# Own rows in two transfers, the layer norm block by block, ten more zero products, and new engine orders in a fused attention and expert kernel

**Profile.** The page is one execution under the profiler, slowest core; times in us unless marked ns, Lnnn a source line. Parts: engine busy times, 40 slices in busy tenths (PEclk is TensorE's granted clock), DMA queues, the critical chain, the costliest instruction groups (busy, mean ns, idle before and its releaser), DMA issues.

```text
span 110.1 us, 2503 instructions; the slowest of 8 cores (107.1 to 110.1 us)
## 1 busy us (share of the span) xinstructions
PE 95.0 (86%) x732; PEld 85.2 (77%) x732; DVE 71.4 (65%) x125; ACT 61.7 (56%) x97; POOL 56.5 (51%) x53
## 2 busy tenths in 40 slices
PE   1930599916999999899999999999999999999980
PEld 1920399916998999799989689998976689996970
DVE  4046868699977989998899993633635802662221
ACT  5014258874569335799655589969783034782310
POOL 5009444992265998007999557999139100002600
PEclk9998559999599999999999999999999999999998
DMA  0989986723430140029932533000000000000002
GB/s 5 170 277 359 303 281 201 257 35 121 155 134 0 15 137 0 0 18 317 410 122 79 206 142 150 0 0 3 0 6 0 0 0 6 0 0 0 0 6 95
DMA packets 4476, 11.04 MB, mean 100 GB/s; under 512 B 496, under 2 KB 880, under 8 KB 4464
## 3 DMA queue, kind: packets, MB, share of 16 engines
q1 hardware_dynamic: 4464, 10.88, 31.0%
HBM read 10.62 MB, written 0.26 MB: 99 GB/s over the span
## 4 chain that ended last, share of the span: by engine, by line
PE 77%; DMA 7%; issue 5%; DVE 5%; ACT 3%; SPq 1%; DVEq 0%; ACTq 0%
PE ffn L630 29%; PE acc L605 17%; PE ring L724 8%; PE ring L733 7%; PE ring L743 7%; DMA xs<-x 7%; PE ring L713 3%; PE ring L676 3%; DVE xn L483 2%; DVE wgt L517 1%; ACT probs L440 1%; PE ring L752 1%; ACT e_hi L384 1%; PE ring L646 1%; PE ring L695 0%
## 5 line engine op out<-in xcount | busy, mean ns | idle before, releaser
L283 POOL TENSOR_TENSOR hid<-gu,wb 128x512 f32<-128x512 f32 x9 | 11.7, 1304 | 28.2 <-DVE gu L586 23.7
L270 POOL TENSOR_TENSOR e_lo<-raw,e_hi 128x768 fp32r<-128x768 f32 x13 | 23.8, 1841 | 0.1
L384 ACT ACTIVATE e_hi<-raw 128x768 fp32r<-128x768 f32 x24 | 19.9, 841 | 4.7 <-PE acc L605 3.8
L554 DVE TENSOR_REDUCE qa<-ring 128x2 fp32r<-128x1024 f32 x16 | 19.3, 1222 | 4.3 <-PE ring L724 4.0
L630 PE MATMUL ffn<-x_hi,e_hi 128*128 128x256 f32 x96 | 20.3, 294 | 0.0
L630 PE MATMUL ffn<-x_hi,e_lo 128*128 128x256 f32 x96 | 19.8, 289 | 0.0
L630 PE MATMUL ffn<-x_lo,e_hi 128*128 128x256 f32 x96 | 19.7, 287 | 0.0
L440 ACT ACTIVATE probs<-ring 128x1024 f32<-128x1024 f32 x16 | 16.1, 1021 | 3.3 <-PE ring L733 3.2
L630 PEld LDWEIGHTS ffn<-x_hi,e_hi 128*128 128x128 f32 x96 | 16.3, 197 | 1.2
L630 PEld LDWEIGHTS ffn<-x_hi,e_lo 128*128 128x128 f32 x96 | 15.4, 197 | 0.0
L630 PEld LDWEIGHTS ffn<-x_lo,e_hi 128*128 128x128 f32 x96 | 15.2, 195 | 0.0
(11 more groups left out here) (102 smaller groups left out, 141.6 us busy)
## 6 DMA issues: line engine op xcount, KB each, us to landing
raw<-experts SPq DMA_DIRECT2D x24, 384.0 KB, 4.3
xs<-x SPq DMA_DIRECT2D x2, 256.0 KB, 6.4
w_raw<-w_proj SPq DMA_DIRECT2D x1, 320.0 KB, 6.2
wo_raw<-w_out SPq DMA_DIRECT2D x1, 256.0 KB, 9.9
out<-xs SPq DMA_DIRECT2D x2, 128.0 KB, 1.8
cs<-cos_sin SPq DMA_DIRECT2D x1, 64.0 KB, 7.5
```

The source lines that it names most:

```text
L270: on.tensor_tensor(e_lo[:, k % SLOTS, :], raw[:, k % RAWS, :], e_hi[:, k % SLOTS, :].bitcast(F32), ALU.subtract).then_inc(done, 1)
L283: on.tensor_tensor(hid[:, j % 2], gu[:, j % GBUF], weights, ALU.mult).then_inc(done, 1)
L384: nc.scalar.activation(e_hi[:, k % SLOTS, :], raw[:, k % RAWS, :], ACT.Copy).then_inc(hi_done, 1)
L554: nc.vector.tensor_reduce(qa[:, b, head:head + 2, M_AT].bitcast(F32R), scores, AX.X, ALU.max, negate=True).then_inc(ring_by_dve, 1)
```

**Timings so far.**

| | before |
|---|---|
| time, median of 3 runs (lowest to highest) | 111.32 us (109.99 to 112.3) |
| profiled execution: its time | 111.75 us |
| span of its slowest core (others 107.1 to 108.5) | 110.1 us |
| mean granted TensorE clock of that core | 0.949 |
| TensorE matmul busy | 95.0 us (86%) |
| VectorE busy | 71.4 us (65%) |
| ScalarE busy | 61.7 us (56%) |
| GpSimd busy | 56.5 us (51%) |
| own and other rows, 256 KB each, issue to landing | 6.4 us |

**Task.**

```python
xn = layernorm(x)                                    # over the last axis
# attention: 16 heads of 16, one shared key and value head
q, k, v = split(xn @ w_attn)                         # 256 + 16 + 16 columns
q, k = rope(q), rope(k)
a = softmax(q @ k.T * 16 ** -0.5) @ v                # per head, over the 512 rows
# experts: 32 of them, the 8 best per token
w = softmax(xn @ gate_kernel)                        # 32 columns
w = top8(w) / sum(top8(w))
f = sum_e w[e] * ((silu(xn @ gate_proj[e]) * (xn @ up_proj[e])) @ down_proj[e])   # 256 -> 96 -> 256
out = x + a @ w_out + f
```

**Patch.** The own rows come in two transfers, one per block, each with its own semaphore. The statistics, mean and `rstd` of the own rows are taken per block (`LN_BLOCKS`), those of the other two blocks together as before. The low part of w_proj (`w_lo`) follows both own `rstd` steps on GpSimd, and the low parts of pieces 0 and 4 move from GpSimd to VectorE. ScalarE takes the high part of piece 0 ahead of that of w_proj. TensorE runs ten more zero products once the first block of rows has landed. The routing weights are made in two steps, the subtraction first and the reciprocal and scaling later. The lists of all engines are in a new order, and some of the steps `lo`, `hid` and `h_lo` move between VectorE and GpSimd. The diff, with the lists cut to their front and to the end of TensorE's:

```diff
@@ -43,7 +43,8 @@
 RINGS = 2
 FBANKS = 3
 GBUF, HBUF = 3, 3
-WARM = 18
+WARM = (18, 10)
+LN_BLOCKS = ((0, 1), (1, 2), (2, 4))
 QPARTS = (slice(0, QH), slice(QH, H))
 FIXED = 8
 SCALE = HD ** -0.5
@@ -52,52 +53,54 @@
 
 
 STEPS = {
-    "sp": [("x",), ("w",), ("load", 0), ("x_other",), ("load", 1), ("cs",), ("load", 2), ("load", 3), ("load", 4),
-           ("load", 5), ("wo",), ("load", 6), ("load", 7), ("load", 8), ("load", 9), ("load", 10), ("load", 11),
-           ("load", 12), ("load", 13), ("load", 14), ("load", 15), ("load", 16), ("load", 17), ("load", 18), ("load", 19),
-           ("load", 20), ("load", 21), ("load", 22), ("load", 23)],
-    "pe": [("warm",), ("xT", 0), ("xT", 1), ("proj", 0), ("proj", 1), ("gate", 0), ("xT_other",), ("up", 0), ("gate", 1),
-           ("kvo",), ("wq",), ("up", 1), ("gate", 2), ("kT",), ("up", 2), ("T1", 0), ("gate", 3), ("S", 0, 1),
-           ("S", 0, 0), ("down", 0), ("down", 1), ("S", 0, 2), ("up", 3), ("down", 2), ("S", 0, 3), ("down", 3),
...
-           ("up", 10), ("oT", 0), ("sT", 3, 1), ("gate", 11), ("out", 0), ("sT", 3, 3), ("up", 11), ("PV", 3),
-           ("down", 19), ("turn", 1), ("down", 20), ("down", 21), ("oT", 1), ("down", 22), ("down", 23), ("out", 1)],
-    "act": [("w_hi",), ("hi", 0), ("x_hi", 0), ("x_hi", 1), ("hi", 1), ("hi", 2), ("take", "proj", 0), ("hi", 3),
-           ("take", "proj", 1), ("tanh", 0), ("x_other",), ("router_exp", 0), ("hi", 5), ("router_exp", 1), ("hi", 4),
-           ("tanh", 1), ("hi", 6), ("take", "kvo"), ("hi", 7), ("take", "wq"), ("wo_hi",), ("q_hi", 0), ("hi", 8),
-           ("hi", 9), ("tanh", 2), ("take", "kT"), ("take", "T1", 0), ("h_hi", 0), ("hi", 11), ("tanh", 3), ("h_hi", 1),
...
-    "dve": [("stats", 0), ("stats", 1), ("mean", 0), ("xn", 0), ("xn", 1), ("stats", 2), ("x_lo", 0), ("stats", 3),
-           ("x_lo", 1), ("mean", 1), ("lo", 1), ("xn_other",), ("lo", 2), ("lo", 3), ("logits",), ("sg", 0), ("gu", 0),
-           ("chosen",), ("weights",), ("sg", 1), ("rope_k",), ("rope_q_sum", 0), ("rope_k_sum",), ("lo", 5), ("k_parts",),
-           ("q_lo", 0), ("shuffle", 5), ("shuffle", 0), ("shuffle", 1), ("gu", 1), ("shuffle", 3), ("sg", 2),
-           ("shuffle", 4), ("shuffle", 7), ("shuffle", 6), ("shuffle", 2), ("gu", 2), ("max", 0, 1), ("sg", 3),
...
-    "pool": [("rstd", 0), ("w_lo",), ("lo", 0), ("rstd", 1), ("rope_q", 0), ("rope_q", 1), ("lo", 4), ("v",), ("lo", 6),
-           ("hid", 0), ("hid", 1), ("h_lo", 0), ("lo", 7), ("h_lo", 1), ("lo", 9), ("hid", 2), ("wo_lo",), ("hid", 4),
-           ("lo", 13), ("lo", 15), ("h_lo", 4), ("lo", 14), ("lo", 18), ("hid", 5), ("h_lo", 5), ("h_lo", 6), ("hid", 7),
...
+    "sp": [("x", 0), ("x", 1), ("w",), ("load", 0), ("x_other",), ("load", 1), ("cs",), ("load", 2), ("load", 3),
+           ("load", 4), ("load", 5), ("wo",), ("load", 6), ("load", 7), ("load", 8), ("load", 9), ("load", 10),
+           ("load", 11), ("load", 12), ("load", 13), ("load", 14), ("load", 15), ("load", 16), ("load", 17), ("load", 18),
+           ("load", 19), ("load", 20), ("load", 21), ("load", 22), ("load", 23)],
+    "pe": [("warm", 0), ("warm", 1), ("xT", 0), ("xT", 1), ("proj", 0), ("proj", 1), ("gate", 0), ("xT_other",),
+           ("up", 0), ("kvo",), ("gate", 1), ("up", 1), ("T1", 0), ("wq",), ("gate", 2), ("kT",), ("up", 2), ("S", 0, 3),
+           ("S", 0, 0), ("gate", 3), ("S", 0, 1), ("down", 0), ("T1", 1), ("down", 1), ("S", 0, 2), ("down", 2),
+           ("S", 1, 1), ("down", 3), ("Tm", 0), ("up", 3), ("T1", 2), ("S", 1, 2), ("gate", 4), ("S", 2, 2), ("sT", 0, 0),
+           ("up", 4), ("sT", 0, 1), ("S", 1, 3), ("gate", 5), ("down", 4), ("sT", 0, 3), ("up", 5), ("S", 1, 0),
...
+           ("down", 15), ("sT", 3, 2), ("gate", 10), ("sT", 3, 0), ("up", 10), ("sT", 2, 1), ("turn", 0), ("gate", 11),
+           ("down", 16), ("sT", 3, 1), ("down", 17), ("oT", 0), ("up", 11), ("PV", 3), ("PV", 2), ("out", 0),
+           ("down", 18), ("turn", 1), ("down", 19), ("down", 20), ("oT", 1), ("down", 21), ("down", 22), ("out", 1),
+           ("down", 23)],
+    "act": [("hi", 0), ("w_hi",), ("x_hi", 0), ("x_hi", 1), ("hi", 1), ("hi", 2), ("take", "proj", 0), ("take", "proj", 1),
+           ("hi", 3), ("hi", 4), ("x_other",), ("router_exp", 0), ("router_exp", 1), ("tanh", 0), ("q_hi", 0),
+           ("take", "kvo"), ("tanh", 1), ("hi", 6), ("hi", 8), ("take", "wq"), ("take", "T1", 0), ("q_hi", 1),
+           ("take", "kT"), ("h_hi", 0), ("tanh", 2), ("h_hi", 1), ("hi", 5), ("hi", 7), ("take", "T1", 1), ("hi", 9),
+           ("take", "Tm", 0), ("hi", 10), ("take", "T1", 2), ("tanh", 3), ("h_hi", 2), ("wo_hi",), ("exp", 0, 0),
...
+    "dve": [("stats", 0), ("mean", 0), ("stats", 1), ("mean", 1), ("xn", 0), ("xn", 1), ("stats", 2), ("stats", 3),
+           ("x_lo", 0), ("mean", 2), ("x_lo", 1), ("lo", 0), ("lo", 1), ("lo", 2), ("xn_other",), ("logits",), ("lo", 3),
+           ("rope_q_sum", 0), ("lo", 4), ("sg", 0), ("chosen",), ("gu", 0), ("rope_k",), ("weights", 0), ("rope_k_sum",),
+           ("q_lo", 0), ("weights", 1), ("rope_q_sum", 1), ("k_parts",), ("sg", 1), ("shuffle", 1), ("shuffle", 0),
+           ("gu", 1), ("hid", 0), ("hid", 1), ("q_lo", 1), ("max", 0, 3), ("max", 0, 0), ("max", 0, 1), ("sg", 2),
+           ("max", 0, 2), ("shuffle", 2), ("max", 1, 1), ("gu", 2), ("hid", 2), ("max", 1, 2), ("sg", 3), ("max", 2, 2),
+           ("shuffle", 5), ("gu", 3), ("sg", 4), ("max", 1, 3), ("shuffle", 3), ("lo", 12), ("gu", 4), ("sg", 5),
...
+    "pool": [("rstd", 0), ("rstd", 1), ("w_lo",), ("rstd", 2), ("rope_q", 0), ("rope_q", 1), ("lo", 6), ("h_lo", 0),
+           ("h_lo", 1), ("lo", 5), ("lo", 7), ("lo", 9), ("v",), ("lo", 10), ("lo", 8), ("h_lo", 2), ("hid", 3),
+           ("hid", 4), ("h_lo", 3), ("hid", 5), ("wo_lo",), ("lo", 15), ("h_lo", 5), ("lo", 14), ("lo", 17), ("lo", 19),
+           ("h_lo", 7), ("hid", 8), ("h_lo", 8)],
 }
 
 
@@ -192,7 +195,8 @@
         ffn = [psum(f"ffn{i}") for i in range(FBANKS)]
         acc = psum("acc")
 
-        zero_done, own_in, other_in, w_in, wo_in, cs_in, out_done = sems("zero_done own_in other_in w_in wo_in cs_in out_done")
+        zero_done, other_in, w_in, wo_in, cs_in, out_done = sems("zero_done other_in w_in wo_in cs_in out_done")
+        own_in = sems(" ".join(f"own_in{b}" for b in range(OB)))
         raw_in = sems(" ".join(f"raw_in{i}" for i in range(RAWS)))
         fixed, bn_done, mv_done, veps_done, rstd_done, xn_done, xT_full, xhi_done = sems(
             "fixed bn_done mv_done veps_done rstd_done xn_done xT_full xhi_done")
@@ -296,7 +300,8 @@
         def _(sp):
             for name, *at in STEPS["sp"]:
                 if name == "x":
-                    sp.dma_start(xs[:, 0:OB, :], x[:, 0:OB, :]).then_inc(own_in, 16)
+                    b = at[0]
+                    sp.dma_start(xs[:, b, :], x[:, b, :]).then_inc(own_in[b], 16)
                 elif name == "x_other":
                     sp.dma_start(xs[:, OB:KB, :], x[:, OB:KB, :]).then_inc(other_in, 16)
                 elif name == "cs":
@@ -330,7 +335,7 @@
 
             for name, *at in STEPS["pool"]:
                 if name == "rstd":
-                    blocks = slice(2 * at[0], 2 * at[0] + 2)
+                    blocks = slice(*LN_BLOCKS[at[0]])
                     pool.wait_ge(veps_done, at[0] + 1)
                     pool.wait_ge(fixed, 1)
                     nc.gpsimd.tensor_tensor(rstd[:, blocks], veps[:, blocks], mhalf[:, blocks], ALU.pow).then_inc(rstd_done, 1)
@@ -467,10 +472,10 @@
             for name, *at in STEPS["dve"]:
                 if name == "stats":
                     k = at[0]
-                    dve.wait_ge(own_in if k < OB else other_in, 16)
+                    dve.wait_ge(own_in[k] if k < OB else other_in, 16)
                     nc.vector.bn_stats(bn[:, k, :], xs[:, k, :]).then_inc(bn_done, 1)
                 elif name == "mean":
-                    first, end = 2 * at[0], 2 * at[0] + 2
+                    first, end = LN_BLOCKS[at[0]]
                     for k in range(first, end):
                         dve.wait_ge(bn_done, k + 1)
                         nc.vector.bn_aggr(mv[:, k, :], bn[:, k, :]).then_inc(mv_done, 1)
@@ -479,7 +484,7 @@
                 elif name in ("xn", "xn_other"):
                     blocks = range(OB, KB) if name == "xn_other" else at
                     for k in blocks:
-                        dve.wait_ge(rstd_done, k // 2 + 1)
+                        dve.wait_ge(rstd_done, min(k, OB) + 1)
                         nc.vector.tensor_scalar(xn[:, k, :], xs[:, k, :], mv[:, k, 0:1], rstd[:, k:k + 1], ALU.subtract,
                                                 ALU.mult).then_inc(xn_done, 1)
                 elif name == "x_lo":
@@ -503,10 +508,11 @@
                         nc.vector.match_replace(out=rest[:, b, :], in_to_replace=top8[:, b, :], in_values=ex[:, b, :],
                                                 imm_value=-1.0).then_inc(rest_done, 1)
```

(34 more changed lines are left out.)

**Predicted.** The prediction took TensorE to bound the kernel, with what could be won lying in the front. Its terms summed as 1.3 + 0.7 + 0.7 = 2.7 us, so 111.3 falls to 108.6 us, range 106.0 to 111.4.

**Effect.** Faster: a run takes 4.4% less time than it did.

The changed kernel takes 106.10 us (median of 4 runs, 105.94 to 106.12), the kernel before beside it 111.47 us (4 runs, 109.99 to 112.3). The ratio is 0.956, with a 95% interval of 0.946 to 0.965: 5.4 us faster. That lies inside the forecast range, 0.1 us above its low end, and is twice the 2.7 us that were forecast.

The account below looks back on a forecast made before the run.

Parts of the forecast that it names:

- First term: Front, own rows: with GpSimd's low parts held back, rows about 2 us sooner, less 0.7 us for ScalarE's order; net 1.3 us.
- Second term: Before the projections: ten zero products shorten TensorE's pause and help hold its clock; 0.7 us counted of up to 2 us.
- Third term: TensorE's 3.2 us wait for routing weights: more ready work ahead of them, though VectorE is loaded with splits; 0.7 us gain.
- The strongest way to the other side: VectorE, given about 2 us more splits, carries the front; query parts and weights come later, TensorE waits 3 us more: 111.8 us.

**Why the prediction was right in direction and wrong in its terms.**

**The main cause.** Most of the gain is that TensorE no longer stands still for 3.2 us in one piece for the routing weights, and that its clock no longer falls behind that wait. In the kernel before it waited 3.2 or 3.3 us for them on seven cores (2.9 us in two parts on the eighth), and from 25 to 30 us its clock averaged 0.63 to 0.90. In the changed kernel the wait is 1.0 to 1.3 us on five cores and none on three (which wait 0.6 to 1.1 us for the key parts), and the clock is 1.00 on all eight. From 20 to 30 us TensorE was busy 8.22 us at a clock of 1.00 in place of 7.12 us at 0.75, as the mean of the cores.

**Why the wait was so long.** In the kernel before GpSimd writes low parts while VectorE makes the routing weights. Two VectorE steps that need 0.2 and 0.4 us took 1.08 to 1.54 and 1.74 to 1.97 us, each ending about when a GpSimd low part of 1.80 us ended. The Trainium skill, page "SBUF — State Buffer", section "SBUF: two separate sides", calls the port pair that VectorE and GpSimd share an exclusive lock: of a GpSimd operation and a VectorE one with two SBUF inputs (or in a two-port mode), whichever starts first holds it for its whole instruction. The traces agree for the first of the two steps, which has two such inputs: where GpSimd began 0.16 us ahead of it, the step took 1.72 us, and where the step began 0.24 us ahead of GpSimd, it took 0.36 us, on two cores of one execution.

**What takes the cost away.** Two remedies were tried alone in the kernel before. With one piece's low part moved from GpSimd to VectorE, behind the weights, both steps ran free, the weights were ready 3.1 us sooner, the waits for them fell to 0.6 to 1.5 us, the clock from 25 to 30 us stayed at 1.00, and the time fell from 111.6 to 107.8 us (ratio 0.971, interval 0.962 to 0.980): 2.9% where the whole change gave 4.4%. With one up product put ahead of the weights on TensorE and GpSimd's low parts left where they were, both steps were still held up on four cores, but the waits there were 1.5 to 1.7 us, and the clock stayed at 1.00 on three of them. The ratio, 0.988 (0.970 to 1.007), doesn't settle the time; the mean span of the eight cores was 105.2 to 106.5 us over five executions, against 106.7 to 108.5 us over twelve of the kernel before and 104.6 to 105.5 us over four with the first remedy. The changed kernel holds both, and the second more fully than the first: the first VectorE step is free on all cores, the second is still held up on five of eight (1.54 to 1.90 us), the weights are ready at 23.6 us on average against 23.3 us before, and TensorE has an up product and query transposes to run ahead of them. With two low parts put back to back in the changed kernel, so that GpSimd held up the key steps ahead of the weights, it took 108.0 us (ratio 0.967 against 0.956). So the collision with GpSimd made the wait as long as it was, and the new order on TensorE covers much of what is left of it; how the gain divides between the two in the changed kernel was not measured.

**First term: the rows come sooner, for 1.3 us. Failed.** The rows of the slowest core did come sooner, by more than the 2 us forecast: normalised at 7.7 us in place of 12.45. But the projection also needs the rows' high parts from ScalarE, which makes them only after piece 0 has landed (9.1 us on that core) and is split, before the change as after it. That caps what sooner rows can win, and the forecast left it out; the split of w_proj, now behind piece 0, adds the 0.7 us that the forecast did count. And the durations that the term was worked out from were those of one core, the one whose rows had landed last. On six of the eight cores the first projection began at 9.0 to 10.2 us before the change, and after it at 10.0 to 11.05 us on all. With the front of the change alone the kernel took 111.4 against 111.6 us, a ratio of 1.004.

**Second term: the clock ahead of the projections, 0.7 us. Not borne out.** From 10 to 17.5 us the clock was 0.81 in the kernel before and 0.81 in the changed one, as means of the eight cores. Without the ten zero products it was 0.78, and the changed kernel took 106.7 us in place of 106.1 us, which the intervals of the ratios don't separate.

**Third term: the wait for the routing weights, 0.7 us. The right place and in part the right reason, and mis-sized.** The forecast put the effect down to ready work in front of the wait, and such work is there and does shorten it. It left out that TensorE's clock falls behind a long wait, though the stretch from 20 to 30 us had 0.86 in it. It had itself read from the trace that normalisations end when GpSimd's low parts end, and did not ask the same of the next slow VectorE steps. With these freed alone the kernel took 3.8 us less by the medians, 3.2 us by the ratio.

**Left out: the orders further on.** They were counted at nothing. A kernel with the whole front, the zero products and the freed weights, in the old order otherwise, took 108.2 us (ratio 0.972), the changed one 106.1 us (0.956). Of the 2 us between them, 1.15 us are idle time of TensorE, as means of the cores: 0.26 us from 20 to 30 us, 0.56 us from 30 to 50 us, 0.33 us from 70 to 90 us.

**The strongest way to the other side** (111.8 us; the 3 us named there on top of 108.6 us make 111.6 us) was that VectorE, with two more pieces to split, would carry the front. VectorE's load did rise, from 8.42 to 9.26 of 10 us between 20 and 30 us as the mean of the cores, and the weights were ready 0.3 us later. But TensorE had other work by then, and that counted for more.

So the range held, by 0.1 us, since errors cancelled, and that is luck: 2.0 us were forecast for rows and clock, where the runs show between nothing and 0.6 us, and 0.7 us for the weights and nothing for the orders, where they show nearly all of the gain.

**What to carry to other kernels.**

When a short VectorE step takes several times its own duration and ends with a GpSimd instruction, move that GpSimd work to a place where nothing waits for VectorE. If it can't be moved, put ready products ahead of the wait on TensorE: a wait of 3.2 us here cost its own length and then a clock of 0.63 to 0.90, while waits of up to 1.3 us in the changed kernel left the clock at 1.00. Read a fix on all cores: here one of the two held steps was still held on five of eight. Look at a front on all cores before pricing it: the slowest core's row may show a landing that the others don't have. Bringing rows sooner is worth nothing while what is made of them, here by ScalarE behind a later landing, still comes when it did.

**What the runs showed of the hardware that was not expected.**

- The order in which two engines start, by 0.1 to 0.2 us, went with about 3 us of a core's span: with GpSimd 0.07 us first 109.1 us, with VectorE 0.24 us first 106.1 us, in one execution and with the same clock (1.00) from 10 to 17.5 us.
- Two GpSimd low parts with only a short copy between them held up two VectorE steps in a row on all cores of the kernel before: one step ended with the first, the next with the second.
- Behind the 3.2 us wait of the kernel before, the clock fell on every core, but by very different amounts (0.63 to 0.90 from 25 to 30 us). Behind waits of 1.3 to 1.9 us it fell on some cores and not on others: in the changed kernel with two of GpSimd's low parts put back ahead of the routing weights, cores 1 and 3 (waits of 1.3 and 1.6 us) kept 1.00, the six others did not.
- The first own rows landed at 4.0 to 6.75 us, depending on the core, when they came in one transfer of 256 KB (first statistics in the trace), and at 3.3 to 3.9 us in one of 128 KB. Three runs of the kernel before ranged over 2.3 us, four of the changed one over 0.2 us; that the even landing is the reason was not tested.
